# A three-pass graph network on one core: which engine makes which half of a source table, where the third pass takes its first gathered group, and how the layer norm of x is cut

### What does this kernel compute?

```
h = relu(layernorm(x))
h = relu(mean over incoming edges of (h[src] @ W1.T + b1))
x = x + mean over incoming edges of (h[src] @ W2.T + b2)
h = relu(layernorm(x))
m = relu(concat(h[src], emb[type]) @ msg_W.T + msg_b)
x = x + layernorm(h + mean over incoming edges of m @ upd_W.T + upd_b) * g + b
```

### What does the change do?

Five edits, none of which changes what is computed.

1. Setup. x's rows are finished in three lots, steps 0 and 1, steps 2 and 3, steps 4 to 6. The rests of the first table are made by GpSimd, which so far waited there, and no longer by VectorE. VectorE's list is put in another order, with two sort operations of the second block (`sort_same(1, ...)`) ahead of a wait.
2. Seam 0 to 1. ScalarE makes only the relu rows, all 14 units in a row. VectorE writes both parts of `htab2`, behind its last bias. GpSimd only clears `agg`. TensorE no longer waits for all rests, but in the first pair of blocks for the unit that it multiplies.
3. Ends of the passes. TensorE starts the products when the last sums are added (`block_added`, `group_added`), no longer on `sums_ready`.
4. Start of pass 2. Its groups stand behind units 3, 6, 9, 11, 14, ... in place of 1, 4, 7, 9, 12, ...; the last stays at 119. `source_hot(0)`, the first unit's one-hot matrices, is made in the seam. Two of the units finished early during pass 2 change places in the order.
5. Tail. `loaded_rows` of the first two tail units stands ahead of the last additions.

```diff
-        SOONER = 4
-        ROW_PARTS = (slice(0, SOONER * STEP), slice(SOONER * STEP, TILES))
+        ROW_LOTS = (0, 2, 4)
+        ROW_PARTS = (slice(0, 2 * STEP), slice(2 * STEP, 4 * STEP), slice(4 * STEP, TILES))
...
-            return (k + 1) * NB[layer] * U // NG[layer] - 1
+            ahead = (0, 0, 2)[layer]
+            return ahead + (k + 1) * (NB[layer] * U - ahead) // NG[layer] - 1
...
-            def row_rest(v):
-                pool.wait_ge(first_part, v + 1)
-                nc.gpsimd.tensor_tensor(htab2[:, in_unit(v), 1, :], h_u[v], htab2[:, in_unit(v), 0, :].bitcast(fp32), ALU.subtract)\
-                    .then_inc(rest_made, 1)
...
+            for i in range(STEPS):
+                for h in range(2):
+                    pool.wait_ge(h_ready[h], 2 * i + 2)
+                    nc.gpsimd.tensor_tensor(htab2[:, tiles(i, h), 1, :], hslot[i % ROW_SLOTS][h],
+                                            htab2[:, tiles(i, h), 0, :].bitcast(fp32), ALU.subtract).then_inc(rest_h[h], 1)
...
-                    if v > 0:
-                        act.wait_ge(rows_scaled, v)
-                        nc.scalar.activation(htab2[:, in_unit(v - 1), 0, :], h_u[v - 1],
-                                             ACT.Copy).then_inc(first_part, 1)
...
+                    if pair == 0 and s < PAIR - 1:
+                        pe.wait_ge(rest_made, [v for v in range(NV) if PAIR_UNITS[s][-1] in tiles_of(v)][0] + 1)
...
-                        pe.wait_ge(rest_made, NV)
+                        pe.wait_ge(rows_biased, NV)
...
-                pe.wait_ge(sums_ready, layer + 1)
+                pe.wait_ge(block_added, OFF[layer] + NB[layer])
+                pe.wait_ge(group_added, GOFF[layer] + NG[layer])
...
-                    if layer == 2 and first:
-                        types_hot_of(0)
-                        source_hot(0)
...
                     if layer == 2 and b == NB[2] - 1:
                         message_rests_of(LAST[2] - 1)
+                        for i in range(NE[2], NE[2] + 2):
+                            loaded_rows(i)
...
+                    for v in range(NV):
+                        dve.wait_ge(rows_scaled, v + 1)
+                        V.tensor_copy(htab2[:, in_unit(v), 0, :], h_u[v]).then_inc(first_part, 1)
+                        dve.wait_ge(first_part, v + 1)
+                        V.tensor_tensor(htab2[:, in_unit(v), 1, :], h_u[v], htab2[:, in_unit(v), 0, :].bitcast(fp32), ALU.subtract)\
+                            .then_inc(rest_made, 1)
...
+                    source_hot(0)
                     for s in range(NE[1], NV + 1):
                         if s < NV:
                             source_rest(s)
```

More of the change, by code:

```diff
@@ L864, in _ @@
                     sp.wait_ge(near_widened, 2 * NB[1] * U)
+                    for k in range(2):
+                        sp.wait_ge(y_stored[k], 16 * len(range(k, NE[1], 2)))
                     for u in range(2):
@@ L989, in clear_sums @@
                 nc.gpsimd.memset(agg[:, TILES * P:], 0.0).then_inc(sums_cleared, 1)
-                if layer == 0:
-                    for v in range(NV - 3, NV):
-                        row_rest(v)
             def table_complete(layer):
@@ L1094, in make_rows @@
                     act.wait_ge(near_stored[k], near_stores(k))
[L1095 to L1100, removed]
-                    if v > 0:
-                        act.wait_ge(rows_scaled, v)
-                        nc.scalar.activation(htab2[:, in_unit(v - 1), 0, :], h_u[v - 1],
-                                             ACT.Copy).then_inc(first_part, 1)
+                for v in range(NV):
+                    act.wait_ge(rows_biased, v + 1)
+                    for j, t in enumerate(tiles_of(v)):
+                        last = nc.scalar.activation(h_u[v][:, j, :], h_u[v][:, j, :], ACT.Relu, scale=has[:, t:t + 1])
+                    last.then_inc(rows_scaled, 1)
             def standard_deviation(layer, i):
@@ L1260, in _ @@
             for i in range(STEPS):
[L1261 to L1264, removed]
+                if i + 1 in ROW_LOTS[1:]:
+                    make_std(ROW_LOTS.index(i + 1))
+                if i in ROW_LOTS:
+                    act.wait_ge(norm_ready, ROW_LOTS.index(i) + 1)
                 own = hslot[i % ROW_SLOTS]
@@ L1773, in make_norm @@
                                        op0=ALU.mult, op1=ALU.mult).then_inc(norm_ready, 1)
[L1775 to L1780, removed]
             def split_over_partitions(value, p0, p1, p2, f0, f1, mask, to):
@@ L2040, in _ @@
             row_stats(1)
+            mean_and_var(0)
             dve.wait_ge(rows_laid, 1)
             sort_tiles(0)
+            make_norm(0)
+            row_stats(2)
+            row_stats(3)
+            mean_and_var(1)
             edge_codes(0)
-            row_stats(2)
             edge_codes(1)
-            row_stats(3)
-            mean_and_var(0)
+            make_norm(1)
+            row_stats(4)
+            row_stats(5)
+            row_stats(6)
+            mean_and_var(2)
             edge_codes(2)
-            make_norm(0)
-            row_stats(4)
             edge_codes(3)
-            row_stats(5)
             edge_codes(4)
-            row_stats(6)
-            mean_and_var(1)
             edge_codes(5)
+            make_norm(2)
             edge_codes(6)
-            own = None
             sort_first(1)
[L2061 to L2073, removed]
+            sort_same(0, 0)
+            sort_same(0, 1)
+            sort_own()
+            sort_ranks(0)
+            own = sort_codes(0, 0)
             sort_codes(0, 1, own)
@@ L2076, in _ @@
             sort_tiles(1)
+            sort_same(1, 0)
+            sort_same(1, 1)
             sort_first(2)
@@ L2079, in _ @@
             make_hots(0)
-            sort_same(1, 0)
-            sort_same(1, 1)
             def make_hot(s, cols, counts=False):
@@ L2463, in group_hot @@
                             dve.wait_ge(rows_stored[2], 32 * len(range(2, STEPS, ROW_SLOTS)))
+                            for h in range(2):
+                                dve.wait_ge(rest_h[h], STEPS)
                         at = g * C - PAIRS_FROM
@@ L2698, in _ @@
                         i = s
-                        loaded_rows(i)
+                        if i >= NE[2] + 2:
+                            loaded_rows(i)
                         dve.wait_ge(products_done, 2 * NV + i - NE[2] + 1)
```

22 lines of the change are left out of this document (11 added, 11 removed).

### What does the profiler show before the change?

How to read it: one execution, slowest core, us unless ns; L and a number is a source line. 1 busy time by engine, 2 the same in 40 slices (tenths; PEclk the granted TensorE clock), 3 DMA queues, 4 the chain that set the end, 5 groups by cost and what they waited for, 6 DMA issues and landing times.

```text
span 1566.9 us, 35151 instructions
## 1 busy us (share of the span) xinstructions
PE 1316.1 (84%) x13033; PEld 1210.5 (77%) x13033; DVE 1096.4 (70%) x2405; ACT 1200.0 (77%) x1381; POOL 1019.6 (65%) x1015
## 2 busy tenths in 40 slices
PE   0488878888888898688999999669999999999993
PEld 0378868877887888467777777569999999899992
DVE  7799999999999998222445334456676777677775
ACT  6578888887798897857888788547677877778773
POOL 1447755667676752877777777367767767667761
PEclk9899999999999999899999999889999999999997
DMA  6355555555556423575556565669989998899982
GB/s 176 112 193 182 204 201 195 190 198 196 193 194 215 162 91 116 144 215 144 165 165 179 165 180 160 215 193 281 299 271 287 290 302 257 293 288 279 281 258 64
DMA packets 208680, 320.98 MB, mean 205 GB/s; under 512 B 31336, under 2 KB 151816, under 8 KB 208504
## 3 DMA queue, kind: packets, MB, share of 16 engines
q1 hardware_dynamic: 180856, 261.99, 51.3%
q0 software_dynamic: 27648, 56.68, 13.7%
HBM read 216.55 MB, written 102.00 MB: 203 GB/s over the span
## 4 chain that ended last, share of the span: by engine, by line
PE 27%; DVE 25%; issue 13%; POOL 10%; ACT 10%; DMA 10%; DVEq 4%; SPq 1%; ACTq 0%; POOLq 0%
PE banks L1375 27%; POOL rows_all L1008 10%; DVE region_b L1850 4%; DMA dst_slots<-dst_tab 4%; DMA rows_all<-table,src_all 4%; DVE dst_hot L1850 3%; ACT near_wide L1312 3%; DVE src_hot L1850 2%; DVE src_in_all L1850 1%; DVEq L2392 1%; DVE region_b L1882 1%; ACT dst_wide L1339 1%; ACT hslot L1073 1%; DVE hot L1850 1%; DMA region_b<-group_types 1%
## 5 line engine op out<-in xcount | busy, mean ns | idle before, releaser
L1008 POOL DMA_INDIRECT rows_all<-table,src_all x864 | 967.4, 1120 | 467.7 <-issue 263.2
L1292 ACT ACTIVATE near<-banks 128x1024 fp32r<-128x1024 f32 (+2 forms) x288 | 237.5, 856 | 88.2 <-PE banks L1375 85.8
L1312 ACT ACTIVATE near_wide<-near_in 128x1024 fp32r<-128x1024 uint8 (+1 forms) x288 | 238.6, 886 | 66.9 <-PE banks L1375 66.3
L1375 PE MATMUL banks<-near,htab 128*128 128x256 f32 x1764 | 280.6, 298 | 0.0
L1339 ACT ACTIVATE dst_wide<-dst_slots 128x1792 fp32r<-128x1792 bf16 (+1 forms) x120 | 190.6, 1588 | 93.7 <-DMA dst_slots<-dst_tab 86.9
L1375 PE MATMUL banks<-near_wide,htab 128*128 128x512 f32 x882 | 230.5, 412 | 10.1 <-ACT near_wide L1312 10.0
L1375 PEld LDWEIGHTS banks<-near,htab 128*128 128x128 f32 x1764 | 232.2, 194 | 3.7
L1297 ACT ACTIVATE near_bytes<-near 128x1792 uint8<-128x1792 f32 (+1 forms) x144 | 229.2, 1591 | 4.6
L1375 PE MATMUL banks<-hot,rows_all 128*128 128x128 f32 x1728 | 216.0, 279 | 12.3 <-DMA rows_all<-table,src_all 12.3
L1375 PEld LDWEIGHTS banks<-hot,rows_all 128*128 128x128 f32 x1728 | 208.5, 196 | 16.2 <-issue 14.5
L1375 PE MATMUL banks<-type_rows,region_b 128*128 128x128 bf16 x1132 | 199.8, 221 | 9.4 <-DVE region_b L2316 9.4
(11 more groups left out here) (235 smaller groups left out, 1903.5 us busy)
## 6 DMA issues: line engine op xcount, KB each, us to landing
dst_slots<-dst_tab SPq DMA_DIRECT2D x60, 448.0 KB
dst_slots<-dst_tab SPq DMA_DIRECT2D x60, 384.0 KB
near_in<-near_tab SPq DMA_DIRECT2D x108, 192.0 KB, 2.7
dst_tab<-dst_hot SPq DMA_DIRECT2D x40, 448.0 KB
near_tab<-near_bytes SPq DMA_DIRECT2D x72, 224.0 KB
dst_tab<-dst_hot SPq DMA_DIRECT2D x40, 384.0 KB
rows_all<-table,src_all POOLq DMA_INDIRECT x864
near_tab<-near_bytes SPq DMA_DIRECT2D x72, 192.0 KB
```

Source lines behind the costliest of these rows:

```text
L1008: nc.gpsimd.indirect_dma_start(out=to[:, c, :], out_offset=None, in_=tab[layer], in_offset=bass.IndirectOffsetOnAxis(ap=cols[:, c:c + 1], ...
L1292: nc.scalar.activation(near[slot][:, at:at + own, :], near_ps[h][:, 0:own, :], ACT.Copy)\
L1312: nc.scalar.activation(wide_piece(n, h), near_slot(n)[:, :, at:at + size, :].rearrange("p b j f -> p j b f"), ACT.Copy).then_inc(near_wide ...
L1375: return nc.tensor.matmul(to, left, right, start=start, stop=stop)
```

### What were the times without the change?

| | us |
|---|---|
| median of 3 runs | 1567.81 (1566.72 to 1572.31) |
| the profiled execution | 1568.69 |
| its span, first to last instruction | 1566.9 |
| mean granted TensorE clock | 0.963 of full speed |
| busy: PE, DVE, ACT, POOL | 1316.1, 1096.4, 1200.0, 1019.6 |

### What did the forecast say?

VectorE bounds pass 0, GpSimd's gathers pass 1; pass 2 can shorten only at TensorE's idle start. Setup 0, first seam 5, second seam with pass 2 8, tail 1.2: 14.2 us off 1568.69, forecast 1554, range 1542 to 1565.

### Did it help?

The kernel now needs 0.74% less time.

| us | kernel before | changed kernel |
|---|---|---|
| median of 20 runs each | 1568.71 (1562.46 to 1575.99) | 1558.94 (1549.19 to 1565.07) |
| the profiled execution | 1568.69 | 1552.91 |
| its span | 1566.9 | 1551.2 |

The ratio of the times is 0.9926, 95% interval 0.9909 to 0.9942: the change makes the kernel 11.6 us faster by the ratio, 9.8 by the medians. The forecast was 14.2 us and 1554. The profiled execution of the changed kernel lies 6 us under its kernel's median, so a difference of the two profiles, 15.8 us, says more than the change is worth. Where these 6 us sit is the first thing that the experiments had to show.

A forecast was written before the change was run, and what follows sets the result against it.

The forecast's parts named there:

- Setup: Start of the kernel: about 9 us gained by VectorE, 10 lost to GpSimd's subtractions; 0 taken, ends -2 and +9.
- the lock: Setup: GpSimd's subtractions block VectorE's two-input operations on the shared SBUF port, taking 10 us from VectorE.
- Rival (a): Setup: no interference between GpSimd and VectorE, so 9 us are gained and the time is 1545; chance 0.14.
- Seam 0 to 1: Between passes 0 and 1: gathers begin up to 7.7 us earlier, less 2.2 for slower gathers; 5 taken.
- rival (b): Start of pass 1: gathers shut out while VectorE writes both table parts, seam -2.4 us, time 1561; chance 0.15.
- Seam 1 to 2: Between passes 1 and 2: TensorE makes the products during VectorE's `If`, so the tail's chain begins 1.7 us earlier.
- Pass 2: Start of pass 2: 3.6 us from earlier one-hots and 2.9 from a shorter TensorE wait for group 0.
- the one-hots made in the seam: Start of pass 2: first unit's one-hots made earlier let TensorE pick at once, gaining 3.6 us.
- the stall for group 0: Start of pass 2: TensorE's 6.95 us wait falls to 4 with the group behind unit 3, gaining 2.9.
- rival (c): Pass 2: TensorE then waits for DMA, only 1.7 of the 8 us stay, time 1560; chance 0.15.
- Rival (d): Pass 2: slots refill too slowly, each of 22 pairs of groups costs 1 us, time 1576; chance 0.06.
- Tail: End of the kernel: 0.6 us from TensorE's wait for VectorE's `If`, 0.6 from a moved addition; 1.2 in all.

The follow-up runs named there:

- e1: Kernel before with only the setup's edit (three lots, GpSimd's 14 subtractions, VectorE's new order): ratio 1.0006 to the kernel before, 0.9 us slower.
- e2: Kernel before with only the edit of the seam between passes 0 and 1: ratio 0.9952 to the kernel before, 7.5 us faster.
- e3: Kernel before with only the start of pass 2 changed (groups further behind, first one-hots in the seam): ratio 0.9971, 4.6 us faster.
- e5: Changed kernel without GpSimd's 14 setup subtractions, that half of the table cleared at the start instead: ratio 0.9891 to the kernel before, 17.1 us faster.
- e9: Changed kernel, three lots kept, with the setup's 14 subtractions back on VectorE: ratio 0.9911 to the kernel before.
- e10: Changed kernel with the first unit's one-hots of pass 2 made behind the seam again, groups unmoved: ratio 0.9921 to the kernel before.
- e7: Changed kernel with pass 2's groups back behind units 1, 4, 7, ..., first unit's one-hots still in the seam: ratio 0.9960 to the kernel before.
- e11: Changed kernel with pass 2's groups four units further behind (behind units 7, 10, ...): ratio 1.0026 to the kernel before.

### Why was the prediction right, and where it was not?

The stages of all profiles, mean of n, in us. Old and new are by the edit that bears on the stage:

| stage | old | new | gain | forecast |
|---|---|---|---|---|
| first statistics to last block addition of pass 0 | 606.5 (3) | 604.1 (8) | 2.4 | 0 |
| to the first gather of pass 1 | 28.5 (3) | 22.8 (11) | 5.7 | 7.7 |
| gathers of pass 1, first to last | 341.4 (3) | 343.3 (10) | -1.9 | -2.2 |
| last block addition of pass 1 to the tail's first operation | 5.4 (4) | 3.3 (10) | 2.1 | 1.7 |
| first gather to last sum of pass 2 | 520.4 (3) | 512.2 (7) | 8.2 | 6.5 |
| from there to the last store | 22.8 (3) | 21.8 (10) | 1.0 | 1.2 |

(The last row leaves out one old profile with a pause of 5.9 us ahead of the products.) These add up to 17.5, less 1.0 for two stretches between them, more than the 10 to 12 us that the times show; the pass 2 row does it, whose old profiles spread from 514.9 to 528.5. The times of the edits alone, -1 (e1), 7.5 (e2) and 4.6 (e3), with 2 to 3 of products and tail in the profiles, add up to about 14 with 3 us of uncertainty on each. For the seam alone the stages give 5.7 - 1.9 = 3.8 us and the times of `e2_seam_only` 7.5, with 4.2 as the lower end; this difference stays open.

**Setup: 0 forecast, right for its reason.** The subtractions' price of 9.5 us (e5) is near what I took for the lock, 10, and that VectorE's own 8 comes to the same was measured (e9). I had ten subtractions at 1 us each; it was eleven, at 0.8. The rows showed it ahead of time: 1.88 for 1.22 us. Rival (a), which needed no interference, is refuted. Of the 2.4 us more, 1.7 are the sort operations in TensorE's wait (1.85 us left of 3.55); the rest is not traced, and the times of e1 allow a gain of 1.9 us at most. The rule in the Trainium skill ("SBUF — State Buffer", section "Who interferes with whom"), one lock held for a whole instruction, agrees: 0.98 us with a GpSimd subtraction, 0.18 without.

**Seam 0 to 1: right in size, partly for a wrong reason.** Three steps make it, in the first pair of profiles. From the last block addition to the first relu it took 5.25 us in place of 4.78: TensorE's products didn't start 0.3 earlier, since it had its own `If` and load to pass (1.89 us of issue), and the first bias came 2.10 us behind them in place of 1.75. ScalarE's relus took 14.55 us where relus and copies had taken 20.0 (621.06 to 641.07), 5.5 us less and not 6.1, since each copy had overlapped its neighbours. From there to the first gather it took 2.93 us, where I had the table's landing alone, 2.1; it was 3.56 with the rests. Together 5.6 us in place of 7.7.

And the gathers weren't slowed beside VectorE's casts and subtractions: the first eight took 0.5 us more in all than eight of 0.94, where I had 2.2. The 1.9 us of the table are lost later, if at all: the ten new profiles spread from 339.9 to 347.8. In the first profile of the changed kernel the first 64 gathers take 84.4 us (84.6 before) and the next 64 87.4 (84.8 before), in single gathers of 1.3 to 2.1 us, by when VectorE has long gone back to its old work. What makes these longer is open. The Trainium skill ("SBUF — State Buffer", section "Who interferes with whom") says, marked as inferred, that `tensor_tensor` takes only the read interface of the shared pair, while descriptor generation needs the write interface; that agrees with 0.94 to 1.12 us beside subtractions. Nor did the casts among them block the gathers fully, which rival (b) weighed: the 0.5 us cover them too. Rival (b) is refuted.

**Seam 1 to 2: 1.7 forecast, 2.1 measured,** by the mechanism named.

**Pass 2: the step failed in its cause, and that its size came near is in part luck.** I gave 3.6 us to the one-hots made in the seam and 2.9 to the stall for group 0. e10 shows that the one-hots are worth nothing, and e7 that without the group's place nothing at all is gained by unit 12. (By the end of the pass e7's profile can't be told from the seven with the new start: last message 510.6 us behind the first gather, their mean 510.3.) What I overlooked stands in the rows I had: TensorE's first work in pass 2 was the type rows of group 0, not a pick, in an order set by the group's place. The start gained more than forecast, unit 12 at 54.7 us (7 profiles) for 65.3 (3), and 2.7 of these 10.6 were given back by the last message, rival (c) in small. That groups stand closer and DMA is as full would do it; no run shows that it does. Part of what was not forecast is the clock. TensorE's busy time and granted clock in ten us at the same distance behind the first gather, in the kernel before and in the changed one:

```profile
1036.00:1046.00 10.00, 8.26 (x72) 0.71 0.67 173
```
```profile
1029.00:1039.00 10.00, 8.00 (x97) 1.00 0.71 203
```

A mean of 0.71 of 2.4 GHz is a mixture of 2.4 and 1.2 GHz. The low clock came while TensorE rested for 6.95 us, and it slowed what followed. The same 16 sums of group 0, in the kernel before and in the changed one:

```profile
1039.40 3.12 PE L1375 MATMUL banks<-hot,rows_all 128*128 128x128 f32 x16
```
```profile
1032.24 1.95 PE L1369 MATMUL banks<-hot,rows_all 128*128 128x128 f32 x16
```

With the seven sums ahead of them (1.86 and 1.10 us) the low clock cost 1.9 us on top of the stall. The new start does not always avoid it: in all three profiles with the old start the clock was at 1.2 GHz for 6.8 us from about 14 to 16 us behind the first gather, but in three of the seven with the new start it fell 16 to 19 us behind it too, for 3.4 to 6.8 us. Those three have unit 12 at 54.5 to 56.2, the other four at 53.8 to 55.0.

**Rival (d), the slot loop,** did not come about in the changed kernel. In e11, where the groups stand four units later still, GpSimd and VectorE show waits of its kind, and the margin was small. That the landing was what decided, as I had it, is not shown.

**Tail: 1.2 forecast, 1.0 measured.**

### What carries over to other kernels?

Before work is moved to a second engine that shares a port with the first, look in the trace for two operations that ended together: the short one's length beside the long one is the price, and here it ate the whole gain. When two engines are fed by each other, what an engine does first behind a seam is set by the written order, so move the item that it waits for in that order before making other inputs earlier. Where executions of one kernel differ by 10 us in the long passes, compare stages at the seams over several profiles, and leave the passes to the times.

### What was not expected of the hardware?

- An operation with one input can be held as well: a `TENSOR_SCALAR` over 128x104 int32 took 1.16 us beside a GpSimd subtraction (shown above, 32.81), and GpSimd's subtraction there took 1.52 for 1.26; it had begun 0.39 us ahead of the end of a VectorE operation with two inputs (32.02, 0.76 us). Alone the `TENSOR_SCALAR` took 0.21 (kernel before, at 27.08). `BATCH_NORM_STATS2` was never held.
- GpSimd need not read to hold VectorE: beside 14 clears, which only write, the `TENSOR_SCALAR` over 128x576 int32 took 4.92 us in place of 0.46, and ended 0.3 us behind the last of them (shown with e5).
- A VectorE cast of 128x384 fp32 took 0.54 or 0.55 us, one of 128x512 0.41 to 0.45 (six of seven; the seventh, between two gathers, 0.62): the narrower is the slower.
